# Choice of experts cut into pieces with a three-function sigmoid, and first SSM step sizes made in the first block's ending

## What was changed

The step sizes of the first SSM unit are computed in the ending of the first block, into a tile `m["dt"]` that lives through both stages (the first block's scratch `prod_N` takes the same memory), and the SSM stage starts without them. In the last slots of `latent_attention`, the choice of the two experts is spread over more slots. The sigmoid, which was one ScalarE exponential, one VectorE addition and one VectorE reciprocal, is Exp, Ln and Exp on ScalarE: exp(-ln(1 + exp(-v))). Three semaphores are added.

```diff
@@ -50,7 +50,7 @@
 
 
 
-    SEMS = (92, 11, 24, 19, 53, 27, 24)
+    SEMS = (95, 11, 24, 19, 53, 27, 24)
     row = [[top.enter_context(nc.semaphore(f"row{p}_{k}")) for k in range(max(SEMS[p::2]))] for p in range(2)]
     stage = [0]
     taken = []
@@ -130,7 +130,7 @@
         NU, U, S = 4, 1024, 4
         W = T + 1
         cols, A, wdt, diag = (m[n] for n in ("cols", "A", "wdt", "diag"))
-        dt = sb(own, "m_dt", [P, 2, U])
+        dt = m["dt"]
         du = sb(own, "m_du", [P, 2, S, W])
         NA, NH = 6, 3
         a = sb(own, "m_a", [P, NA, S, W])
@@ -152,13 +152,12 @@
             @block.tensor
             def _(pe):
                 def step(n):
-                    if n >= 1:
-                        pe.wait_ge(s_dte, ONE + n)
+                    if n >= 2:
+                        pe.wait_ge(s_dte, ONE + n - 1)
                     for k in range(2):
                         mm = nc.tensor.matmul(ps[:, k], wdt[:], xn_T[:, U * n + 512 * k:U * n + 512 * k + 512], start=True, stop=True)
                     mm.then_inc(s_dtp, 1)
 
-                step(0)
                 for r, (n, m) in enumerate(items):
                     y = ps[:, 4 + 2 * (n % 2):6 + 2 * (n % 2)].rearrange("p b (t c) -> p (b t) c", t=4)
                     if m == 0 and n >= 2:
@@ -178,7 +177,7 @@
             @block.scalar
             def _(act):
                 def step_exp(n):
-                    act.wait_ge(s_dtp, ONE + n + 1)
+                    act.wait_ge(s_dtp, ONE + n)
                     if n >= 2:
                         act.wait_ge(s_at, ONE + (n - 1) * NS_)
                     nc.scalar.activation(dt[:, n % 2], ps[:, 0:2].rearrange("p b t -> p (b t)"), ACT.Exp, bias=cols[:, 0:1]).then_inc(s_dte, 1)
@@ -193,12 +192,11 @@
                     nc.scalar.activation(s_tok[:, 8 * n:8 * n + 8, :], ps[:, 4 + 2 * (n % 2):6 + 2 * (n % 2)].rearrange("p b (t c) -> p (b t) c", t=4),
                                          ACT.Copy).then_inc(s_yt, 1)
 
-                step_exp(0)
                 act.wait_ge(s_pad, ONE + 1)
                 first_of_batch(0)
                 for r, (n, m) in enumerate(items):
-                    if m == 0:
-                        act.wait_ge(s_dt, ONE + n + 1)
+                    if m == 0 and n >= 1:
+                        act.wait_ge(s_dt, ONE + n)
                     if r >= NA:
                         act.wait_ge(s_g, ONE + r - NA + 1)
                     nc.scalar.activation(a[:, r % NA, :, 1:W], dt[:, n % 2].rearrange("p (b t) -> p b t", b=S), ACT.Exp,
@@ -213,7 +211,7 @@
             @block.vector
             def _(dve):
                 def clip(n):
-                    dve.wait_ge(s_dte, ONE + n + 1)
+                    dve.wait_ge(s_dte, ONE + n)
                     nc.vector.tensor_scalar(dt[:, n % 2], dt[:, n % 2], 0.001, 0.02, ALU.max, ALU.min).then_inc(s_dt, 1)
 
                 def rise(n):
@@ -221,7 +219,6 @@
                     nc.vector.tensor_tensor(du[:, n % 2, :, 2:W], u[:, :, 1:T], u[:, :, 0:T - 1], ALU.subtract).then_inc(s_du, 1)
 
                 rise(0)
-                clip(0)
                 for r, (n, m) in enumerate(items):
                     if m == 0:
                         dve.wait_ge(s_du0, ONE + n + 1)
@@ -261,7 +258,7 @@
         U8 = mybir.dt.uint8
         state = sb(own, "state", [P, B, 3 * C])
         U, N, R = sb(own, "l_U", [P, B, C]), sb(own, "l_N", [P, B, C]), sb(own, "l_R", [P, B, C])
-        Bm, prod_N = sb(own, "l_B", [P, B, C]), sb(own, "l_prod", [P, B, C])
+        Bm, prod_N = sb(own, "l_B", [P, B, C]), m["dt"]
         w = sb(own, "l_w", [P, 2, WCOLS])
         hmask = sb(own, "l_hmask", [P, 4])
         means = sb(own, "l_means", [P, NL + 1, B])
@@ -304,7 +301,7 @@
         start_program()
 
         s_const, s_acc = sem("const"), sem("acc")
-        s_par, s_A, s_mch = (sem("m_" + n) for n in ("par", "A", "chain"))
+        s_par, s_A, s_mch, p_dt, a_dt, d_dt = (sem("m_" + n) for n in ("par", "A", "chain", "pdt", "adt", "ddt"))
         s_bn, s_ag, s_ln, s_rs, s_nm = (sem("g_" + n) for n in ("bn", "ag", "ln", "rs", "nm"))
         s_pn, s_an, s_mean, s_turn, s_xt, s_xc, s_gram, s_S = (sem("g_" + n) for n in ("pn", "an", "mean", "turn", "xt", "xc", "gram", "S"))
         s_w, s_mask, s_kwd, s_spread, s_k = pair("l_w"), sem("l_mask"), sem("l_kwd"), sem("l_spread"), sem("f_k")
@@ -593,6 +590,10 @@
                     rest(u)
                 back(NCH - 1)
                 quant_T(NCH - 2, 1)
+                pe.wait_ge(s_par, ONE + 48)
+                for k in range(2):
+                    mm = nc.tensor.matmul(ps[:, 4 + k], m["wdt"][:], xn_T[:, 512 * k:512 * k + 512], start=True, stop=True)
+                mm.then_inc(p_dt, 1)
                 normal_T(NCH - 1, 0)
                 quant_T(NCH - 1, 2)
 
@@ -843,6 +844,8 @@
                 residual(NCH - 1)
                 normal(NCH - 1)
                 quant_scales(NCH - 1)
+                dve.wait_ge(a_dt, ONE + 1)
+                nc.vector.tensor_scalar(m["dt"][:, 0], m["dt"][:, 0], 0.001, 0.02, ALU.max, ALU.min).then_inc(d_dt, 1)
                 quant_round(NCH - 1)
 
             @block.scalar
@@ -974,6 +977,8 @@
                     nc.scalar.preload_act_table_set(LOG_EXP)
                 deviations(NCH - 1, d_ag, a_ln, a_rs, NCH)
                 quant_T(NCH - 2, 1)
+                act.wait_ge(p_dt, ONE + 1)
+                nc.scalar.activation(m["dt"][:, 0], ps[:, 4:6].rearrange("p b t -> p (b t)"), ACT.Exp, bias=m["cols"][:, 0:1]).then_inc(a_dt, 1)
                 quant_steps(NCH - 1)
                 normal_T(NCH - 1)
                 quant_T(NCH - 1, 2)
@@ -1276,7 +1281,7 @@
         xqT, wgu_T, wd_T = sb(own, "q_xqT", [P, B * T]), sb(own, "q_wguT", [P, 2 * F1]), sb(own, "q_wdT", [P, KC, C])
         m = {n: sb(own, "m_" + n, shape) for n, shape in (
             ("par", [P, 3, NS_]), ("cols", [P, 2]), ("A", [P, NS_]), ("Ai", [P, NS_]), ("coef", [P, NS_]), ("csum", [P, 2]),
-            ("wdt", [P, P]), ("diag", [P, NS_ + 1, P]))}
+            ("wdt", [P, P]), ("diag", [P, NS_ + 1, P]), ("dt", [P, 2, 4 * T]))}
         first_layer(xqT, wgu_T, wd_T, m)
         state_space(m)
         fp4_ffn(xqT, wgu_T, wd_T, [(win[:], d["a2"]), (we[:], d["We"]), (cmask[:], d["cmask"]), (rank[:], d["rank"]), (eb[:], d["r_bias"])])
@@ -2220,8 +2225,13 @@
                         take_queries(s // 4 + 1)
                     if s % 4 == 1 and s >= 9:
                         projected((s - 9) // 4)
+                    if s == NS + 1:
+                        nc.scalar.activation(sg[:], by_tile, ACT.Exp, scale=-1.0).then_inc(s_sig, 1)
+                        act.wait_ge(s_sig, ONE + 1)
+                        nc.scalar.activation(sg[:], sg[:], ACT.Ln, bias=1.0).then_inc(s_sig, 1)
                     if s == NS + 2:
-                        nc.scalar.activation(sg[:], by_tile, ACT.Exp, scale=-1.0).then_inc(s_sig, 1)
+                        act.wait_ge(s_sig, ONE + 2)
+                        nc.scalar.activation(sg[:], sg[:], ACT.Exp, scale=-1.0).then_inc(s_sig, 1)
 
             @block.vector
             def _(dve):
@@ -2251,31 +2261,42 @@
                 ch = Chain(dve, s_ch)
                 over_experts = lambda v: v[:, :, None].broadcast_to([P, NT, NX])
 
-                def first_choice():
+                def largest():
+                    ch.settle()
+                    ch.did(nc.vector.tensor_reduce(top[:], bi[:], AX.X, ALU.max))
+
+                def candidates(h):
+                    ch.settle()
+                    ch.did(nc.vector.tensor_tensor(h[:], bi[:], over_experts(top), ALU.is_equal))
+                    ch.settle()
+                    ch.did(nc.vector.tensor_tensor(h[:], h[:], rank[:, None, 0:NX].broadcast_to([P, NT, NX]), ALU.mult))
+
+                def first_of(h):
+                    ch.settle()
+                    ch.did(nc.vector.tensor_reduce(tmp[:], h[:], AX.X, ALU.max))
+                    ch.settle()
+                    ch.did(nc.vector.tensor_tensor(h[:], h[:], over_experts(tmp), ALU.is_equal))
+
+                def biased():
                     dve.wait_ge(s_v, ONE + B)
                     ch.did(nc.vector.tensor_tensor(bi[:], by_tile, eb[:, None, :].broadcast_to([P, NT, NX]), ALU.add))
+
+                def without_first():
                     ch.settle()
-                    first_largest(ch, bi[:], NX, rank, top[:], hot[:], tmp[:])
-
-                def second_choice():
                     ch.did(nc.vector.scalar_tensor_tensor(out=bi[:], in0=hot[:], scalar=-3e38, in1=bi[:], op0=ALU.mult, op1=ALU.add))
+
+                def chosen_sigmoids():
                     ch.settle()
-                    first_largest(ch, bi[:], NX, rank, top[:], hot2[:], tmp[:])
-
-                def sigmoids():
                     ch.did(nc.vector.tensor_tensor(hot[:], hot[:], hot2[:], ALU.add))
-                    dve.wait_ge(s_sig, ONE + 1)
-                    ch.did(nc.vector.tensor_scalar(sg[:], sg[:], 1.0, None, ALU.add))
```

(20 more changed lines are left out.)

## The program it belongs to

```python
x = L0_attn_inputs_embeds                       # (16, 256, 128)
for block in (0, 1, 2, 3):
    xn = layernorm(x)
    x = x + mix[block](xn) * silu(ffn[block](xn))

# mix[1], the SSM
log_dt = einsum('blh,gh->blg', u, W_dt) + b_dt
dt = clip(exp(log_dt), 0.001, 0.02)
A = -exp(A_log)                                 # (128, 16)
A_bar = exp(einsum('blh,hn->blhn', dt, A))
...                                             # linear recurrence over the 256 tokens of a sequence

# ffn[3], experts: 16 of them, 2 per token
logits = xf @ gate_w.T
scores = sigmoid(logits)
_, topk_idx = top_k(logits + expert_bias, 2)
topk_w = take_along_axis(scores, topk_idx, axis=-1)
topk_w = topk_w / (topk_w.sum(-1, keepdims=True) + 1e-10)
...                                             # each token's experts, weighted by topk_w
```

## The kernel as it stood

| What | Value |
|---|---|
| time, median of 3 runs | 2035.57 us |
| the profiled execution's own time | 2032.82 us |
| its span | 2031.0 us |
| TensorE busy | 1868.9 us, 92% of the span |
| VectorE busy | 1403.2 us, 69% |
| ScalarE busy | 1214.2 us, 60% |
| GpSimd busy | 792.2 us, 39% |
| mean granted TensorE clock | 0.963 of full speed |
| SSM scan, L232, x64 | 140.9 us, 2275 ns each |
| SSM decay m_a, L204, x64 | 70.9 us, 1144 ns each |
| product that sums the states, L171, x1024 | 128.9 us, 287 ns each |

### Profiler output for the unedited kernel

One profiled execution on the slowest core, in us unless ns is written; L12 is line 12 of the kernel. 1 busy time (PEld: TensorE's weight loads), 2 busy tenths in 40 slices (PEclk: granted clock), 3 DMA queues, 4 the chain that ended last, 5 costly groups with the idle time before them and its releaser, 6 DMA issues. The chain is left out here.

```text
span 2031.0 us, 42496 instructions
## 1 busy us (share of the span) xinstructions
PE 1868.9 (92%) x17397; PEld 1336.9 (66%) x17397; DVE 1403.2 (69%) x2045; ACT 1214.2 (60%) x2385; POOL 792.2 (39%) x506
## 2 busy tenths in 40 slices
PE   7999999996998778799999999996799999979998
PEld 5888774454897557566666667674566666646665
DVE  3343346766998973587878787873699999975555
ACT  4444445675543675466767666764599999962222
POOL 2111115552000660034444444444788888830000
PEclk9999999997999988799999999997799999989999
DMA  3110000000000002000000000000100000005442
GB/s 84 29 28 23 23 15 1 1 1 0 1 1 10 1 1 66 14 2 1 2 2 2 2 2 2 2 2 1 37 2 2 2 2 2 2 9 124 95 95 58
DMA packets 34465, 37.90 MB, mean 19 GB/s; under 512 B 7680, under 2 KB 22688, under 8 KB 34272
## 3 DMA queue, kind: packets, MB, share of 16 engines
q1 hardware_dynamic: 34272, 35.17, 6.8%
HBM read 32.61 MB, written 2.56 MB: 17 GB/s over the span
## 5 line engine op out<-in xcount | busy, mean ns | idle before, releaser
L2317 POOL TENSOR_TENSOR b_lg<-b_lg,b_decay 128x2048 f32<-128x2048 f32 x64 | 291.3, 4552 | 47.6 <-DVE b_lg L2238 47.5
L1947 POOL TENSOR_TENSOR gl_AT<-gl_AT 128x768 f32<-128x768 f32 x64 | 130.3, 2036 | 298.8 <-DVE gl_AT L1892 298.8
L2199 ACT ACTIVATE b_lg<-b_lg,b_nm 128x256 f32<-128x256 f32 x512 | 217.6, 502 | 6.9 <-DVE b_nm L2243 6.9
L2238 DVE TENSOR_SCALAR b_lg<-ps 128x2048 f32<-128x2048 f32 x64 | 146.7, 2291 | 37.9 <-PE ps L2101 36.7
L2118 PE MATMUL ps<-eye,b_lg 128*128 128x128 f32 x1024 | 141.1, 281 | 17.5 <-ACT b_lg L2199 13.3
L2243 DVE TENSOR_REDUCE b_nm<-b_lg 128x8 f32<-128x2048 f32 x64 | 145.7, 2276 | 1.7 <-POOL b_lg L2317 1.5
L2118 PEld LDWEIGHTS ps<-eye,b_lg 128*128 128x128 f32 x1024 | 113.7, 143 | 50.2 <-ACT b_lg L2199 22.9
L232 DVE TENSOR_TENSOR_SCAN m_g<-m_du,m_a 128x1028 f32<-128x1028 f32 x64 | 140.9, 2275 | 2.4 <-ACT m_a L204 1.3
L171 PE MATMUL ps<-m_diag,m_g 128*128 128x128 f32 x1024 | 128.9, 287 | 13.8 <-DVE m_g L232 11.2
L171 PEld LDWEIGHTS ps<-m_diag,m_g 128*128 128x128 f32 x1024 | 124.0, 201 | 21.2 <-DVE m_g L232 19.8
L2432 ACT ACTIVATE x_a<-ps,x_b 128x512 f32<-128x512 f32 x72 | 49.5, 687 | 135.3 <-PE ps L2384 121.8
(11 more groups left out here) (388 smaller groups left out, 4622.4 us busy)
## 6 DMA issues: line engine op xcount, KB each, us to landing
x_gb<-gate_rows SPq DMA_DIRECT2D x14, 1024.0 KB, 9.8
l_w<-in_wl SPq DMA_DIRECT2D x12, 386.5 KB, 3.2
x_res<-in_x SPq DMA_DIRECT2D x8, 256.0 KB, 3.9
x_gb<-gate_rows SPq DMA_DIRECT2D x16, 128.0 KB, 2.9
out<-x_res SPq DMA_DIRECT2D x8, 256.0 KB, 2.3
x_w<-in_x_w SPq DMA_DIRECT2D x3, 576.0 KB, 4.7
l_spread<-kw_rows SPq DMA_DIRECT2D x12, 64.0 KB
l_spread<-kw_rows SPq DMA_DIRECT2D x12, 48.0 KB
```

Source lines behind the costliest of these rows:

```text
L1947: nc.gpsimd.tensor_tensor(A[:, 0], A[:, 0], A[:, 1], ALU.add).then_inc(s_sum, 1)
L2199: ins = nc.scalar.activation(lg[:, s % LG, k // 2, k % 2], lg[:, s % LG, k // 2, k % 2], ACT.Exp, bias=nm[:, s % LG, k:k + 1])
L2238: nc.vector.tensor_scalar(lg[:, s % LG].rearrange("p g t k -> p (g t k)"), ps[:, 0:4].rearrange("p g k -> p (g k)"), -CLAMP, CLAMP, ALU.ma ...
L2317: nc.gpsimd.tensor_tensor(lg[:, s % LG].rearrange("p g t k -> p g (t k)"), lg[:, s % LG].rearrange("p g t k -> p g (t k)"), decay[:].rearr ...
```

## A guess before measuring

The prediction took dependent work at stage edges, where all engines meet at a barrier, to bound the time. Step sizes 5.2 plus choice 4 gave 9.2 us off 2035.57: 2026.4 us, range 2023.4 to 2030.4.

## Timing with the edit

New time over old: 0.9954, so close to no change.

The kernel with the change takes 2024.16 us (median of 11 runs, 2019.6 to 2029.95) where the kernel before takes 2034.03 us (11 runs of the same comparison, 2029.89 to 2036.34). The ratio is 0.9954, with a 95% interval of 0.9945 to 0.9963: 9.4 us less (0.0046 of 2034), between 7.5 and 11.2. The forecast was 9.2 us less. As a time the forecast was 2026.4 us, from a kernel before at 2035.57; in this comparison the kernel before was 1.5 us lower than that.

A forecast was written before the change was run, and what follows sets the result against it.

The forecast's parts named there:

- The step sizes, forecast 5.2 us: Start of the SSM stage: first scan near 488.2 us instead of 493.47, 5.2 us gained.
- the added products into TensorE's idle time of the ending: First block's tail: the 3.68 us of step-size matmuls were expected to fit in TensorE's 3.38 us idle ahead of its transposes.
- padding, a small copy and one `m_a`: SSM stage's start: all that stays ahead of the first scan; copy 0.20 us, `m_a` 1.15 us.
- ScalarE and VectorE take the exponential and the clip while they wait: First block's tail: both engines do this step-size work while waiting for the quantisation chain; no separate size given.
- what is saved ahead of the barrier is saved at the end: Stage edges, where all engines meet at a barrier: time saved there counts in full, 5.2 us for the step sizes.
- The choice, forecast about 4 us: Choice of experts: earlier copy, added ScalarE functions, shorter normalisation wait and fuller clock, together about 4 us gained.
- The copy behind the first choice: Choice of experts: transposed-weights copy behind four operations instead of six, about 1.4 us sooner; TensorE waited 3.41 us for it.
- ScalarE's Exp and Ln: Choice of experts: 0.62 us each, now before a copy that TensorE needs, giving back some 1.2 us.
- The wait for the last normalisation: End of the choice: TensorE's 4.58 us wait falls to about 1.3 us without the 3.35 us reciprocal, 3.3 us gained.
- this half microsecond: End of the choice: projection and gate transposes may run at the full clock after the shorter idle, half a microsecond more.
- The forecast's strongest way to the other side: SSM stage: longer half clock limits scans, quantisation delayed; gives back 9 us, costs 5 more, 2040 us; chance of slower 0.03.

## Looking back

### Why the prediction was right in its sum, and where its terms were off

The change made the kernel faster by 9.4 us (ratio 0.9954, 0.9945 to 0.9963), and the forecast was 9.2 us. The main cause is that chains of dependent work at the edges of stages became shorter, while the engines' busy times stayed. By the times most of it is the choice of experts: with the choice alone changed the kernel took 0.9956 of the time before (0.9943 to 0.9968), 8.9 us less. There 22.35 us passed between the choice's first operation and the transposes of the gates, and 16.35 with the change. With the step sizes alone moved it took 0.9984 (0.9973 to 0.9995), 3.3 us less. There the stretch from the last residual addition of the first block to the SSM stage's first scan became 5.0 us shorter, 13.69 us instead of 18.64, but that lead did not reach the end in every execution.

**The step sizes, forecast 5.2 us.** The forecast put the added products into TensorE's idle time of the ending and left padding, a small copy and one `m_a` ahead of the first scan. That held: 1.58 us from the stage's first instruction to the scan instead of 6.91, which is 5.33 us. The term "ScalarE and VectorE take the exponential and the clip while they wait" was mis-sized by 0.37 us for what it does to GpSimd. The clip started 0.17 us ahead of GpSimd's scaling of the last chunk and ran beside it for 0.52 us, and that scaling, on which the quantisation chain hangs, took 1.43 us instead of 1.06. With the clip moved behind the rounding, this scaling took 1.06 us again and the one beside which the clip then ran took 1.44. The Trainium skill, in "SBUF — State Buffer", section "SBUF: two separate sides", says that VectorE, in a mode that uses both of its ports or with two inputs in SBUF, and GpSimd contend for one pair of ports, held for a whole instruction by whichever came first while the other is blocked. The two traces agree in direction; the loss, 0.37 and 0.38 us, is less than the 0.52 us of overlap. The stretch from residual addition to first scan took 13.67 to 13.69 us in all five traces with this part, and 18.50 to 18.64 us in the three without it.

**The lead of the step sizes is not always kept to the end.** The forecast counted the 5.2 us in full, as "what is saved ahead of the barrier is saved at the end". Of the five traces with the moved step sizes, four are 3.6 to 5.2 us ahead of the kernel before at the choice's first operation, some 1300 us later; in the fifth (the pieces of the choice with the former sigmoid) all of it was gone, 5.2 us ahead at the first scan and 0.9 us behind at the choice. With the step sizes alone moved, six of twelve runs took 2025.8 to 2028.33 us and six took 2032.1 to 2034.09 us, where the kernel before had a median of 2033.22. The slower six had the lower mean granted clock (0.961 to 0.964 against 0.965 to 0.967). In the fifth trace most of the lead goes between 640 and 860 us, where the traces show the granted clock between 0.50 and 1.00 at the edges of stages. Why the clock falls longer in some executions was not shown.

**The choice, forecast about 4 us, in the trace 6.0.** Of its steps, these held. The copy behind the first choice came 1.57 us sooner (2.77 us behind the first operation instead of 4.34; forecast 1.4). ScalarE's Exp and Ln gave TensorE a new wait of 1.27 us instead of 0.25, 1.0 us (forecast 1.2). The wait for the last normalisation fell from 4.58 to 1.41 us, 3.2 us (forecast 3.3), because the 3.35 us reciprocal is gone from VectorE's chain: with the pieces kept and only the former sigmoid put back, last copy to last normalisation took 9.61 us instead of 6.85. The last projection ran at the full clock, 0.5 us. The forecast had this half microsecond for the projection and the gate transposes together; the transposes, which start where the stretch of 6.0 us ends, gave another 0.45 us, so that the first gated product of the next stage stood 6.4 us further ahead. The Trainium skill, in "VectorE: DVE Perf Modes", section "First, the fixed hardware budget", says that the reciprocal is an iterative divide, repeated 8 times, in VectorE's pipeline; the trace agrees in kind, with 3.35 us against 0.69 for a multiplication of the same 128x512 shape.

The term that was mis-sized most is the first one: TensorE's wait for the copy was priced by its own length only. Behind the 3.41 us wait of the kernel before, TensorE was granted the half clock (1.2 of 2.4 GHz, a mean of 0.57 over 4 us), and the transposes and weighings up to the projection took 4.07 us. Behind the 1.83 us wait they took 2.45 us at the full clock. Those 1.6 us are nearly all that the forecast lacked. That it is the clock, and not the order of the choice, two traces show from both sides. In the kernel before, with four unused products filling the wait and the choice untouched, the same work took 2.45 us at a granted clock of 1.00, and the stretch 20.79 us instead of 22.35; its time, 0.9990 of the time before (0.9977 to 1.0004), isn't clear of zero. With the new order, a wait of 1.83 us and the half clock (the pieces with the former sigmoid) it took 4.07 us. So the shorter wait does not always give the 1.6 us: three of the four traces with a wait of 1.83 or 1.85 us kept the full clock.

**Why the sum came out right all the same.** In part this is luck, as terms that were off in both directions cancelled. The choice brought 6.4 us up to the first gated product where about 4 were forecast, and the lead of the step sizes was between nothing and 5 us where 5.2 were forecast. One more loss is in the last stage: TensorE stands 3.06 us instead of 1.85 at the wait for the broadcast gates, and in the profiled execution it then had the half clock for some microseconds (0.72 over the 6 us from 1818, where before it had 1.00 behind that wait), so that between the first gated product and the first down projection 18.4 us pass instead of 16.7. It was 18.4 us again with the clip moved behind the rounding (a wait of 3.25 us), but 16.7 with the choice alone changed (3.04 us, full clock); so this 1.7 us isn't in every execution. The profiled pair ends 10.4 us apart: 5.2 us at the choice's first operation, 11.6 at the first gated product, 9.9 at the first down projection. How often each part is lost was not measured.

The forecast's strongest way to the other side, a longer half clock in the SSM stage and a delayed quantisation, for 2040 us, cost next to nothing. From the first scan to the next stage's first product 152.0 us passed after and 152.5 before, and the quantisation was delayed by the 0.37 us only.

**The two halves of the choice.** From its first operation to the gate transposes: 22.35 us before, 21.24 with the pieces alone (the former sigmoid kept), 19.42 with the three functions alone (the choice in its former places), 16.35 with both. The clock has to be taken out of all four. Before and with the pieces alone, the half clock cost 1.6 us behind the first wait (4.07 less 2.45) and 0.5 us in the end; with the three functions alone 1.6 us; with both nothing. Without these it would be 20.2, 19.1, 17.8 and 16.35 us. So the pieces alone are worth 1.1 us, since the 1.6 us that they save at TensorE's first wait cost 0.5 us at its last one (5.09 us instead of 4.58), and 1.4 us on top of the three functions; the three functions are worth 2.4 to 2.8 us. The other 2.1 of the 6.0 us are the clock.

**What stays open.** Executions of one kernel lay up to 13 us apart (2021.24 to 2034.08 us with the pieces and the former sigmoid). The timed runs bear out the sizes of the whole and of the choice, but they don't show that the step sizes add to the choice: 9.4 us with both and 8.9 us with the choice alone. For the parts below 5 us the traces carry the sizes, one execution for each kernel.

### What to carry to other kernels

Price a wait of TensorE twice, by its length and by what the work behind it costs at the half clock: here the work behind a 3.4 us wait took 1.6 us more than at the full clock, nearly half of the wait again. The shorter wait did not always keep the clock (three traces of four), so such a gain is worth counting only in part. At the edges of stages look for work whose inputs are ready much sooner and for idle engines ahead of the barrier, and check which operation of another engine it will run beside. In a chain behind which an engine waits, spread independent pieces so that each copy stands behind few of them, and move a slow operation to an engine with time to spare, in slots where that engine isn't about to be waited for. A lead of a few microseconds that is won far ahead of the end may be lost in the stages between: look at the single times, and at the lead at one instruction after another in several traces, before the median is put down to it.

### What the runs showed of the hardware that was not expected

- The granted clock behind a short wait isn't fixed by the wait's length in these traces. At the copy behind the first choice TensorE kept the full clock behind waits of 1.83, 1.85 and 1.85 us and had the half clock behind another of 1.83 us; behind 3.28, 3.41 and 3.41 us it had the half clock for most of the next 4 us. At the wait for the gates it kept the full clock behind 0.59, 1.38, 1.85, 2.92 and 3.04 us and lost it behind 2.53, 3.06 and 3.25 us.
- Executions of one program on one core differed with the granted clock: with only the step sizes moved, six runs took 2025.8 to 2028.33 us at a mean clock of 0.965 to 0.967, and six took 2032.1 to 2034.09 us at 0.961 to 0.964.
- A clip of 128x1024 on VectorE, 0.68 to 0.69 us long, lengthened a GpSimd product of 128x512 that ran beside it from 1.06 to 1.43 us in one place and to 1.44 us in another.
- A sigmoid of 128x512 as Exp, Ln and Exp on ScalarE costs 0.62, 0.63 and 0.63 us; addition and reciprocal on VectorE cost 0.43 and 3.35 us.
